# Norm statistics taken in the stage before, and queries computed chunk by chunk

## What was changed

The first attention now takes the memory stage's mean and variance of tiles 0 to 13, each right after that tile's output is added to h, and POOL makes their reciprocal deviations there. The last two tiles' statistics are taken in the memory stage. There DVE scales the first two tiles of each block and ACT the other two, as rstd * h + shift, with shift = -mean * rstd from DVE. PE takes turns between transposing a chunk and multiplying the chunk before it with wq.

```diff
+    LATE_AT = {DC * (tile + 2) + 1: tile for tile in range(late.tiles)}
...
+                def late_scale(tile):
+                    one = slice(tile, tile + 1)
+                    pool.wait_ge(late_moment_ready, tile + 1)
+                    pool.tensor_scalar(late_shifted[:, one], late.moment[:, one, 1], 1e-5, None, ALU.add).then_inc(late_step, 1)
+                    pool.wait_ge(late_step, tile + 1)
+                    pool.tensor_tensor(late.rstd[:, one], late_shifted[:, one], minus_half[:, one], ALU.pow).then_inc(late_ready, 1)
...
+                    if tiles.start >= LEAD + 2:
+                        late_scale(tiles.start - LEAD - 2)
+                for tile in range(TILES - LEAD - 2, late.tiles):
+                    late_scale(tile)
+                pool.wait_ge(late_ready, late.tiles)
...
+                def late_stats(tile):
+                    dve.wait_ge(h_added, tile + 1)
+                    dve.bn_stats(late_stat[:, tile, :], h[:, tile, :]).then_inc(late_stat_ready, 1)
+                    dve.wait_ge(late_stat_ready, tile + 1)
+                    dve.bn_aggr(late.moment[:, tile, :], late_stat[:, tile, :]).then_inc(late_moment_ready, 1)
...
+                    if n in LATE_AT:
+                        late_stats(LATE_AT[n])
...
         pool.wait_ge(const, 2)
-        for j in range(NBLK):
-            pool.wait_ge(moment_ready, j * BT + BT)
-            if j:
-                pool.wait_ge(rstd_ready, j)
-            pool.tensor_scalar(shifted[:], moment[:, j % 2, :, 1], 1e-5, None, ALU.add).then_inc(pool_step, 1)
-            pool.wait_ge(pool_step, j + 1)
-            if j >= 2:
-                pool.wait_ge(xn_ready, (j - 1) * BT)
-            pool.tensor_tensor(rstd[:, j % 2, :], shifted[:], minus_half[:], ALU.pow).then_inc(rstd_ready, 1)
+        pool.wait_ge(moment_ready, LAST)
+        pool.tensor_scalar(shifted[:], moment[:, late.tiles:, 1], 1e-5, None, ALU.add).then_inc(pool_step, 1)
+        pool.wait_ge(pool_step, 1)
+        pool.tensor_tensor(rstd[:, late.tiles:], shifted[:], minus_half[:], ALU.pow).then_inc(rstd_ready, 1)
...
+        def normalise(j, t):
+            tile = ORDER[j] * BT + t
+            act.wait_ge(shift_ready, 1 if tile < late.tiles else 2)
+            nc.scalar.activation(xn[:, tile, :], h[:, tile, :], ACT.Identity, bias=shift[:, tile:tile + 1],
+                                 scale=rstd[:, tile:tile + 1]).then_inc(xn_high, 1)
...
+        def take_query(j):
+            act.wait_ge(q_done, j + 1)
+            nc.scalar.activation(query[:, ORDER[j] * BLK:(ORDER[j] + 1) * BLK], gu[j % 2][:],
+                                 ACT.Copy).then_inc(query_ready, 1)
...
+        normalise(0, 2)
+        normalise(0, 3)
+        act.wait_ge(small_in, 48)
+        nc.scalar.activation(wq[:, 0], wq_raw, ACT.Copy).then_inc(wq_high, 1)
         for j in range(NBLK):
             for k in range(DC):
                 high(j, k)
-            if j < AHEAD:
-                split_high(j)
-            act.wait_ge(q_done, j + 1)
-            nc.scalar.activation(query[:, ORDER[j] * BLK:(ORDER[j] + 1) * BLK], gu[j % 2][:],
-                                 ACT.Copy).then_inc(query_ready, 1)
+                if k < 2 and j + 1 < NBLK:
+                    normalise(j + 1, 2 + k)
+                if k == 2 and j:
+                    take_query(j - 1)
+                if k == 3 and 1 <= j <= AHEAD:
+                    split_high(j - 1)
+        take_query(NBLK - 1)
         act.wait_ge(zeros_ready, 1)
         act.wait_ge(query_ready, NBLK)
         tile_queries(0)
...
-        def stats(j):
-            b = ORDER[j]
-            if j:
-                dve.wait_ge(moment_ready, j * BT)
-            for t in range(BT):
-                dve.bn_stats(stat[:, t, :], h[:, b * BT + t, :]).then_inc(stat_ready, 1)
-            dve.wait_ge(stat_ready, (j + 1) * BT)
-            if j >= 2:
-                dve.wait_ge(xn_ready, (j - 1) * BT)
-                dve.wait_ge(pool_step, j - 1)
-            for t in range(BT):
-                dve.bn_aggr(moment[:, j % 2, t, :], stat[:, t, :]).then_inc(moment_ready, 1)
-        def normalise(j):
-            b = ORDER[j]
-            dve.wait_ge(rstd_ready, j + 1)
-            for t in range(BT):
-                dve.tensor_scalar(xn[:, b * BT + t, :], h[:, b * BT + t, :], moment[:, j % 2, t, 0:1],
-                                  rstd[:, j % 2, t:t + 1], ALU.subtract, ALU.mult).then_inc(xn_ready, 1)
+        def shifts(tiles):
+            dve.scalar_tensor_tensor(out=shift[:, tiles], in0=moment[:, tiles, 0], scalar=-1.0, in1=rstd[:, tiles],
+                                     op0=ALU.mult, op1=ALU.mult).then_inc(shift_ready, 1)
+        def last_stats():
+            for t in range(LAST):
+                dve.bn_stats(stat[:, t, :], h[:, late.tiles + t, :]).then_inc(stat_ready, 1)
+            dve.wait_ge(stat_ready, LAST)
+            for t in range(LAST):
+                dve.bn_aggr(moment[:, late.tiles + t, :], stat[:, t, :]).then_inc(moment_ready, 1)
+        def normalise(j, t):
+            tile = ORDER[j] * BT + t
+            dve.tensor_scalar(xn[:, tile, :], h[:, tile, :], moment[:, tile, 0:1], rstd[:, tile:tile + 1],
+                              ALU.subtract, ALU.mult).then_inc(xn_low, 1)
...
-        stats(0)
-        stats(1)
+        shifts(slice(0, late.tiles))
+        normalise(0, 0)
+        normalise(0, 1)
+        last_stats()
         dve.wait_ge(wq_high, 1)
         dve.tensor_tensor(wq[:, 1], wq_raw, wq[:, 0].bitcast(F32), ALU.subtract).then_inc(wq_ready, 1)
         for j in range(NBLK):
-            normalise(j)
-            if j >= 1:
-                low(j - 1)
-                if j - 1 < AHEAD:
+            for k in range(DC):
+                low(j, range(k, k + 1))
+                if j == 0 and k == 3:
+                    dve.wait_ge(rstd_ready, 1)
+                    dve.wait_ge(moment_ready, LAST)
+                    shifts(slice(late.tiles, TILES))
+                if k < 2 and j + 1 < NBLK:
+                    normalise(j + 1, k)
+                if k == 3 and 1 <= j <= AHEAD:
                     split_low(j - 1)
-            if j + 2 < NBLK:
-                stats(j + 2)
-        low(NBLK - 1)
+        dve.wait_ge(xn_high, NBLK * 2)
+        dve.wait_ge(xn_low, NBLK * 2)
...
-                    pe.wait_ge(xn_ready, min(j + 1, NBLK) * BT)
+                    pe.wait_ge(xn_low, min(j + 1, NBLK) * 2)
+                    pe.wait_ge(xn_high, min(j + 1, NBLK) * 2)
                 if j * DC + k >= 2:
...
-            if j == 0:
+        def query_chunk(j, k):
+            pe.wait_ge(xT_ready, j * DC + k + 1)
+            if j == 0 and k == 0:
                 pe.wait_ge(wq_ready, 1)
-            if j >= 2:
+            if j >= 2 and k == 0:
                 pe.wait_ge(query_ready, j - 1)
-            for k in range(DC):
-                ins = product(pe, gu[j % 2][:], [wq[:, i, k * P:(k + 1) * P] for i in range(2)],
-                              [xT[:, i, k, :] for i in range(2)], k == 0, k == DC - 1)
-            ins.then_inc(q_done, 1)
+            ins = product(pe, gu[j % 2][:], [wq[:, i, k * P:(k + 1) * P] for i in range(2)],
+                          [xT[:, i, k, :] for i in range(2)], k == 0, k == DC - 1)
+            if k == DC - 1:
+                ins.then_inc(q_done, 1)
+        for e in range(NBLK * DC):
+            turn_block(e // DC, ORDER[e // DC], range(e % DC, e % DC + 1))
+            if e:
+                query_chunk((e - 1) // DC, (e - 1) % DC)
+        query_chunk(NBLK - 1, DC - 1)
         pe.wait_ge(query_ready, NBLK)
...
+        late = Part()
+        late.tiles = TILES - 2
+        late.moment = ctx.enter_context(nc.sbuf_tensor("late_moment", [P, TILES, 2], F32))
+        late.rstd = ctx.enter_context(nc.sbuf_tensor("late_rstd", [P, TILES], F32))
```

More of the change, by code:

```diff
@@ L1017, in _, with attention_stage @@
                 layer2(NA + NB - 1)
-def attention_stage(nc, h, ident, place, weight, ysort, bound, a):
+def attention_stage(nc, h, ident, place, weight, ysort, bound, late, a):
     HEADS, HD = 16, 32
@@ L1092, in attention_stage @@
         ones = s.sb("ones", [P, P])
+        late_stat = s.sb("late_stat", [P, TILES, 6])
+        late_shifted = s.sb("late_shifted", [P, TILES])
         prob = raw[:, 0, 0:4 * P].rearrange("p (s a x k) -> p s a x k", s=2, a=2, x=2)
@@ L1136, in attention_stage @@
         bound_ready = s.sem("bound_ready")
+        late_stat_ready = s.sem("late_stat_ready")
+        late_moment_ready = s.sem("late_moment_ready")
+        late_step = s.sem("late_step")
+        late_ready = s.sem("late_ready")
         def batch_of(tile):
@@ L1504, in _, with memory_mlp_stage @@
                         pe.matmul(turn[0][:, 0, 0:3], ones[:], size_total[:], start=True, stop=True).then_inc(mean_done, 1)
-def memory_mlp_stage(nc, h, ident, a, s, bank, plan):
+def memory_mlp_stage(nc, h, ident, late, a, s, bank, plan):
     part = Part()
@@ L1536, in memory_mlp_stage @@
```

(43 more changed lines are left out.)

## The program it belongs to

```python
h = h + attn0(layernorm(h))
x = layernorm(h)                                  # (h - mean) / sqrt(var + 1e-5), per token
queries = (x @ W_q).reshape(2, n, 64)             # W_q: 512 x 128
...                                               # top 8 keys of each half, then the top 8 of their pairs
ew = silu(einsum('nh,nkh->nk', x, down_embed[indices])) * softmax(scores)
h = h + (silu(x @ gate_w) * (x @ up_w)) @ down_w + einsum('nk,nkh->nh', ew, up_embed[indices])
```

## Where the time went without the edit

| what | before |
|---|---|
| median of 3 runs (lowest, highest) | 2297.76 us (2297.59, 2301.52) |
| the profiled execution: its time, its span | 2290.98 us, 2289.2 us |
| PE busy, span of the whole | 2131.8 us (93%) |
| PE / DVE busy, 700 to 1000 us (first attention) | 285.81 / 198.56 of 300 us |
| PE / DVE / ACT busy, 1000 to 1076 us | 51.06 / 43.46 / 25.13 of 76 us, granted clock 0.82 |
| PE / DVE busy, 1076 to 1200 us (MLP units) | 122.39 / 106.76 of 124 us, granted clock 1.00 |
| DVE bn_stats of a tile, 1000 to 1076 us | x16, mean 680 ns |
| DVE bn_aggr | x16, mean 157 ns |
| DVE scaling of a tile | x16, mean 536 ns |
| ACT high part / DVE low part of a chunk | x16 each, mean 598 / 686 ns |
| ACT high part / DVE low part of an MLP weight unit | mean 1482 / 1754 ns |
| DVE low part of wq | 0.66 us |
| query products, start to start | 0.43 us in the first block (1023.69 to 1027.53 us), 0.23 to 0.24 in the last |
| idle PE before transposes, 1000 to 1076 us | 17.8 us: 11.0 by the scaling, 6.8 by low parts |

### One profiled run, no edit

One profiled execution on the slowest core, in us unless ns is written; L12 is line 12 of the kernel. 1 busy time (PEld: TensorE's weight loads), 2 busy tenths in 40 slices (PEclk: granted clock), 3 DMA queues, 4 the chain that ended last, 5 costly groups with the idle time before them and its releaser, 6 DMA issues.

```text
span 2289.2 us, 37416 instructions
## 1 busy us (share of the span) xinstructions
PE 2131.8 (93%) x14662; PEld 1801.4 (79%) x14662; DVE 1457.2 (64%) x3056; ACT 867.6 (38%) x1412; POOL 550.5 (24%) x506
## 2 busy tenths in 40 slices
PE   6999899999976999958999999999899999789998
PEld 4777799999976888846878878788878888677777
DVE  4445577677746766564899999974655555674332
ACT  4332566666633443323333333333322222222221
POOL 0122545555423210011334434410000000540000
PEclk9999899999998999979999999999999999999999
DMA  4110677877844220012677767652311111220000
GB/s 167 47 47 1 226 272 258 272 267 264 274 165 176 78 78 27 2 48 80 226 251 260 258 227 261 231 207 91 88 35 29 34 34 37 83 79 19 19 19 19
DMA packets 81086, 300.76 MB, mean 131 GB/s; under 512 B 14800, under 2 KB 15312, under 8 KB 79632
## 3 DMA queue, kind: packets, MB, share of 16 engines
q0 software_dynamic: 41168, 177.70, 22.9%
q1 hardware_dynamic: 39744, 120.67, 15.5%
HBM read 271.48 MB, written 14.25 MB: 125 GB/s over the span
## 4 chain that ended last, share of the span: by engine, by line
PE 32%; DVE 16%; issue 3%; DMA 2%; SPq 1%; ACT 1%; POOL 0%; DVEq 0%; POOLq 0%; ACTq 0%
PE mem_bank L97 7%; PE mem_bank L98 6%; PE mem_bank L99 6%; PE mem_bank L2624 5%; PE mem_bank L2636 4%; DVE h L1861 2%; DVE mem_found L1843 2%; DVE mem_w L1759 2%; PE mem_bank L2417 1%; DVE mem_hid L1881 1%; DVE mem_hidT L1890 1%; SPq L2249 1%; DMA at_raw<-at_qT 1%; PE mem_bank L2403 1%; DVE ter_ln_stat L168 0%
## 5 line engine op out<-in xcount | busy, mean ns | idle before, releaser
L97 PE MATMUL tok_ps<-tok_xT,tok_w 128*128 128x256 f32 (+1 forms) x770 | 239.8, 311 | 1.9 <-DVE tok_xT L682 1.9
L98 PE MATMUL tok_ps<-tok_xT,tok_w 128*128 128x256 f32 (+1 forms) x770 | 235.3, 306 | 0.0
L99 PE MATMUL tok_ps<-tok_xT,tok_w 128*128 128x256 f32 (+1 forms) x770 | 235.2, 305 | 0.0
L97 PE MATMUL mem_bank<-mem_xT,mem_w 128*128 128x512 f32 x512 | 201.5, 394 | 0.0
L99 PE MATMUL mem_bank<-mem_xT,mem_w 128*128 128x512 f32 x512 | 199.6, 390 | 0.0
L98 PE MATMUL mem_bank<-mem_xT,mem_w 128*128 128x512 f32 x512 | 199.2, 389 | 0.0
L674 DVE TENSOR_TENSOR tok_w<-tok_landing,tok_w 128x1792 fp32r<-128x1792 f32 x65 | 131.4, 2026 | 95.3 <-ACT tok_w L590 95.3
L1648 POOL DMA_INDIRECT mem_found<-in_experts,mem_row x128 | 132.3, 1033 | 237.1 <-DVE h L1861 209.9
L2624 PE MATMUL mem_bank<-ter_xT,ter_w 128*128 128x512 f32 x704 | 163.9, 394 | 5.9 <-DVE ter_hid L2596 5.9
L2624 PEld LDWEIGHTS mem_bank<-ter_xT,ter_w 128*128 128x128 f32 x704 | 133.7, 190 | 35.5 <-issue 7.4
L97 PEld LDWEIGHTS tok_ps<-tok_xT,tok_w 128*128 128x128 f32 x770 | 147.2, 191 | 9.6 <-issue 2.3
(11 more groups left out here) (326 smaller groups left out, 5577.5 us busy)
## 6 DMA issues: line engine op xcount, KB each, us to landing
mem_raw<-in_w_mlp SPq DMA_DIRECT2D x64, 768.0 KB, 5.7
tok_x_in<-in_x SPq DMA_DIRECT2D x16, 640.0 KB, 5.6
ysort<-tok_ybuf SPq DMA_DIRECT2D x38, 256.0 KB, 6.0
at_sized<-in_w_ter SPq DMA_DIRECT2D x12, 704.0 KB, 4.7
ter_raw<-in_w_ter SPq DMA_DIRECT2D x33, 256.0 KB, 3.0
at_raw<-in_w_at SPq DMA_DIRECT2D x8, 1024.0 KB, 6.2
at_raw<-at_qT SPq DMA_DIRECT2D x128, 64.0 KB, 2.0
at_raw<-at_kT SPq DMA_DIRECT2D x64, 64.0 KB, 2.0
```

What stands on the lines that cost most here:

```text
L97: pe.matmul(out, left[0], right[0], start=start, stop=False)
L98: pe.matmul(out, left[0], right[1], start=False, stop=False)
L99: return pe.matmul(out, left[1], right[0], start=False, stop=stop)
```

## Measured

The edit saved 0.69% of the run time.

The changed kernel takes 2284.32 us (median of 4 runs, 2281.24 to 2285.44) against 2297.84 us before: a ratio of 0.9931, 95% interval 0.9916 to 0.9946. In a later comparison the same file took 2290.37 us (9 runs, 2281.08 to 2296.41) against 2298.58 us (26 runs, 2293.37 to 2307.86): 0.9968, 0.9953 to 0.9984. The one trace of the kernel before is of a short execution: 2290.98 us, 6.8 us under its median.

What follows compares the result with a forecast made beforehand. The prediction took the memory stage's opening as bound by handoffs, not any engine, with TensorE 99% busy behind it: 2297.8 - 16 (opening) + 2 (statistics in the first attention) = 2284 us, 8 times in 10 within 2279 to 2290.

Steps and rivals of the forecast that it cites:

- the opening of the memory stage: Memory stage's start up to its first gate product: bound by handoffs, not by any engine; gate product about 16 us earlier.
- The start: Memory stage's opening: ACT's weight load of wq, begun at 1010.03, holds the start; queries can run from about 1012 us.
- The pace: Chunks of transposes and queries in the opening: first two about 2.3 us each at 1.2 GHz, other 14 at 1.4.
- some handoffs: Opening's other 14 chunks: 1.4 us taken for each, against 1.24 at 2.4 GHz, as some handoffs are left.
- The statistics in the first attention: 14 statistics of about 0.9 us added on VectorE there; 2 us charged in all, last two tiles most of a microsecond each.
- The first part: First attention, before the last two tiles: most added statistics cost little, one standing in a VectorE gap of 0.82 us.
- 95% busy: First attention: TensorE is 95% busy where VectorE takes the 14 added statistics; 2 us charged for them in all.
- the low clock in the opening: Strongest contrary case: 1.2 GHz through all sixteen chunks, 37 us, gain 4; with 13 us of statistics, 2307 us; slower 0.03.
- The sum: Whole kernel: 2297.8 less 16 us from the opening plus 2 us for the statistics gives 2284 us.

## Afterwards

### Why the prediction was right, and where a step of it was wrong

**The main cause of the gain is the opening of the memory stage: 48.92 us became 34.39** (34.68 in a second trace). The prediction had 16 us for it; it is 14.2 to 14.5 in the two traces of the changed kernel. With the transposes and the query products put back into the old order, everything else of the change kept, the opening took 43.77 us and the kernel 2298.84 against 2298.58 before: 9.4 us of the gain are the interleaving, part of it by way of the clock (0.77 over that opening against 0.86). With the sharing alone undone (VectorE scaling all tiles) it took 34.69: the sharing gives nothing that can be seen; in a kernel with the old order it was not tried. The remaining 5.1 us are left for the early statistics; the trace shows them as transposes that begin 1.9 us into the stage and not 8.3. That part was not run by itself.

**The start.** The prediction said that the load of wq, not the norm, would then hold the start, and put the first query product 5.8 us in. It came at 6.35, behind ACT's copy of wq, which waited for its transfer until 4.3 us: the right cause, with a copy 0.5 us later than before. One reading was off, though no term rests on it: of the 11 us that TensorE waits for the first transposes of the kernel before, only 8.3 lie inside the stage; the rest is the end of the first attention.

**The pace.** Two chunks at 1.2 GHz, 14 at 1.4 us: predicted 24.2 us from the first query product to the last, measured 25.7 (1020.09 to 1045.81). Two chunks together took 2.8 us (1025.64 to 1028.45), as forecast, but 4.2 where a weight split of VectorE, 1.76 us long, stood between two low parts; that happened twice and cost 2.8 us. The first two chunks, 3.9 us and not 4.6, and a last chunk without transposes gave part of it back. I had allowed for "some handoffs" and not named the splits. This mis-sized term, with the 0.6 us of the start, is the opening's miss.

**The statistics in the first attention: the step that failed.** The prediction charged 2 us for taking 14 tiles' statistics there, most of it as two delays of most of a microsecond on the last two tiles. The first part held: over tiles 0 to 12 TensorE was busy without a break and took 211.15 us against 211.45. The tail, the three tiles after that, did not: 33.29 became 38.12, 39.24 and, with the attention's part of the change alone, 38.61 us, and that kernel was 5.0 us slower than before. The step put no price on TensorE's clock. In the first tile of the tail the cost is mainly that clock and not VectorE's time: the granted clock over that tile was 1.00 before and 0.65 to 0.76 in five traces with the statistics, and the tile took 13.65 to 14.87 us where it had taken 11.20. Without the last two statistics it was 1.00 again and the tile took 11.19 us; with them, and idle transposes in TensorE's waits, it was 1.00 and 11.86. So the delay itself, with the transposes, was the forecast most of a microsecond (0.66), and the clock came on top with 1.8 to 3.0. In the second tile, 11.20 us before and 13.6 to 13.8 with the statistics, their share is not shown: without the last two statistics it still took 13.25 us, at a clock of 0.74. The prediction argued from a TensorE that is 95% busy; that is the mean of a stretch without a break and of ends such as this tail, where it works 8.8 of 11.2 us. I had feared the low clock in the opening, where it cost little, and not in the tail. The Trainium skill, "TensorE: Matmul & The Clock Gate", Part 1, calls it "a clock gate" whose "default state is throttled, and activity releases the throttle"; the pair with and without idle transposes agrees.

**The sum.** 16 - 2 = 14 us was forecast; the traces give 14.5 - 4.8 = 9.7 and 14.2 - 5.9 = 8.3. The first comparison showed 13.5, the second 8.2. The second agrees with what the touched parts account for; the 4 to 5 us more of the first lie outside them, where the traces of altered kernels differ by 12 us in the start of the first attention (701.4 to 713.4) and by 5.5 us behind the gate product (1233.15 to 1238.66). The one trace of the kernel before, from a short execution, has the earliest start of all, 698.34. What makes the start vary so, and whether the moved buffers have a share in it, stays open. That 2284 met the first median so closely is in part luck: the gain of the opening was put 1.5 to 1.8 us too high and the cost of the tail 2.8 to 3.9 too low, two misses in the same direction, and the 4 to 5 us from outside the touched parts covered them. The second median, 2290.37, lies just above the 2279 to 2290 that were given.

### What to carry to other kernels

Where an opening goes transpose, split, multiply, let the multiply of one chunk run while the next is split; it paid 9 of 14 us here, and moving elementwise work to the other engine paid nothing, as VectorE was not full (busy 23.9 of 34.7 us when it did all the scaling). VectorE's work hidden in another stage was free where TensorE had no gap (211 us here); in that stage's tail the same 0.9 us of VectorE lets TensorE wait, and with the clock it became 2.4 to 3.7 us in the first tile of the tail. Look at how busy TensorE is in the very stretch that receives the work, and at its granted clock, and leave the last tiles to the next stage: with two tiles fewer the tail was 3.3 to 4.8 us shorter, in one trace, and the opening took 34.62 us, no more than with them.

### What the runs showed of the hardware that was not expected

TensorE dropped to its lower clock in the tail without ever standing still for more than a microsecond: ahead of the fall at about 979.3 us the timeline of the changed kernel has waits of 0.67, 0.92 and 0.42 us between short products. The kernel before has 0.68 and 0.92 at the same places and none at the third, and kept its clock. After the fall the matmuls of 512 columns started 0.43 us apart and not 0.23. The Trainium skill, "TensorE: Matmul & The Clock Gate", Part 1, has 426.7 ns from start to start for 512 columns at the lower clock and 215.7 ns at the full one; the first agrees, the second is about 0.015 us below these rows.

The fall is not the same in each execution: the second tile of the tail, without any statistics, ran at 1.00 in one kernel (11.20 us) and at 0.74 in another (13.25 us), with the same instructions. The opening of the memory stage, with the same instructions, took 34.39 us at 0.86 in one trace and 35.57 at 0.81 in another, where the clock fell behind a wait of 1.64 us for a weight split. Idle transposes, four at a time, held the clock up and cost less than they saved in the first tile of the tail, 11.86 us against 13.65 to 14.87; for the whole kernel no gain was shown.

The same scaling of a 128 x 512 tile took ScalarE 807 ns and VectorE 564 ns (means in the opening of the changed kernel).
